# The second half of a two-layer perceptron in float16 parts, with its setup and weight splitting moved and a tile stage reordered

## The chip, the core and the metric

The kernel runs on one core of a Trainium2 chip. The metric is the device time of one execution in microseconds (us). TensorE (PE) multiplies matrices, VectorE (DVE), ScalarE (ACT) and GpSimd (POOL) work on elements, SyncE (SP) issues DMAs; ACT and POOL issue some too.

## The reference

Four residual stages on x of 8 batches x 256 rows x 1024 columns, each on a layer norm of x and gated by a tanh. Cut to what matters:

```
q = conv1(x, to_q_w, to_q_b); k = conv1(source, to_k_w, to_k_b); v = k
k = einsum('bdm,mk->bdk', k, proj_k); v = einsum('bdm,mk->bdk', v, proj_k)
scores = einsum('bdhn,bdhk->bhnk', qh, kh) / DH ** 0.5        # 16 heads of 16, 128 landmarks
prob = softmax(scores)
msg = conv1(einsum('bhnk,bdhk->bdhn', prob, vh), merge_w, merge_b)
h = conv1(concatenate([x, msg]), mlp_w1, mlp_b1)               # 512 -> 512
h = relu(batch_norm(h))
return conv1(h, mlp_w2, mlp_b2)                                # 512 -> 256

x = x + tanh(g_xattn[0]) * L0_xattn(layernorm(x), ctx)         # the function above
x = x + tanh(g_ffn[0]) * (layernorm(x) @ identity.T)
x = x + tanh(g_xattn[1]) * L1_xattn(layernorm(x), ctx, ctx)    # linear attention, 8 heads
x = x + tanh(g_ffn[1]) * L1_ffn(layernorm(x))                  # quantized gate, up, down
```

## The kernel before

**Phase 1, attention.** Every engine's program is written out by hand as a software pipeline over steps s = -2 to 9, each of 16 beats k. Step s does for batch s the scores (`ps`), their exponentials (ACT, `PT`) and the weighing of the values (`pv`); for batch s+2 the projections (`pj`) in beats 0 to 6; for batch s+1 the maxima of its scores, four beats ahead (`pm`, and DVE's `NMAX`, L936); for batch s-1 layer 1 of the perceptron in beats 8 to 15, and for batch s-2 layer 2 in beats 0 to 7 (both in banks `pw`). Queues run in order, and semaphores tie the engines together.

Layer 1 has two parts. The x part is already in float16 parts: weights and data are each split into a high part (a cast) and a low part (what the cast lost), and three products (high x high, high x low, low x high; `PRODUCTS`) take the place of one in float32. The weights are `W1P`, the data `XW`. The message part (`W1M`, `MSG`) and layer 2 (`W2T`, `H`) are float32 products. One float32 product is two records of PE in the trace.

**The chain of the messages.** The last weighing of batch s-1 falls into beat 1 of step s. Its sums go through memory to `SUMS`; DVE inverts them in beat 4 (`invert`, L952); SP stores the inverses and loads them back as `INV`, broadcast over partitions (`inverses`, L331 and L336); DVE multiplies the messages with them in beat 7 (`scale`, L958, both halves of the rows); PE's message products of beat 8 wait for that. Around it DVE works off, in the order of the beats, `NMAX`, the low parts of the queries (L926), the residual (L968) and the key parts (L917, L919). POOL casts the high x parts (L1105, L1110) and adds a bias to the residual (L1116).

**Setup and weights.** `W1P`, `W1M` and the constants of batch norm are made on DVE in step -1 (`layer_top`, `merged_constants`; L790 to L829). The weights of phase 2 are read in 20 lots, once to be measured (7 lots in each of steps 0 to 2, their maxima shared through memory in step 3) and again to be split into float16 parts (8 lots in step 6, 4 in step 7, 8 in step 8).

**Phase 2, tiles.** 16 tiles of 128 rows x 1024. In the round of tile s PE multiplies by the identity weights (`t_pa<-IT,t_XT`, 48 products in two halves), sums keys and values, turns the quantized data of tile s-1 (`turn_q`), multiplies down for tile s-2, gate for s-1, turns x of tile s+1, multiplies up for s-1, does the linear attention of s, turns the exponentials of s+1 (`turn_e`) and turns the result back (`turn_back`, in bank `t_pa`). DVE reads that bank to make `t_XB` (L1678); the identity product of the next tile takes the same bank. `t_YD` (L1748) reads the down product's bank. All of PE's products are recorded at one line, L369 in phase 1 and L1296 in phase 2.

## Time and profile before

| what | us |
|---|---|
| median of three runs (lowest, highest) | 1309.3 (1305.7, 1310.79) |
| the profiled execution | 1307.84 |
| its span in the trace | 1306.0 |
| PE busy in it | 1110.0 (85%) |
| DVE busy | 799.0 (61%) |
| ACT busy | 565.8 (43%) |
| POOL busy | 250.7 (19%) |
| attention begins step 0 at, step 2 at, step 6 at, ends at | 119.33, 249.21, 551.46, 756.88 |

The span is what the trace covers; 1.84 us of the profiled execution lie around it. The profiled execution is 1.46 us under the median. Engine shares are means over stages that differ, so the stages are read one by one. In the view of stretches a row gives the stretch, its length, the busy time of PE, of PE's weight loads (PEld), DVE, ACT and POOL with the number of instructions, the mean granted clock of PE as a share of full speed, the DMA share and GB/s. In a timeline a row gives start, duration, engine, line, operation, tiles, shapes and count, and in brackets the idle time ahead of it with what ended it.

### The profile page before, as it was taken

The page shows a single profiled execution, that of the slowest core. Times are in us where ns is not written, and L with a number is a line of the kernel's source. Part 1 is how long each engine was busy: PE and PEld are TensorE (multiplying, and loading weights), DVE is VectorE, ACT ScalarE, POOL GpSimd, SP SyncE. Part 2 cuts the span into 40 slices and gives each one's busy share as a digit, 9 for nine tenths or more (in the row PEclk, how much of TensorE's full clock was granted, in tenths as well). Part 3 has the DMA queues.
Part 4 walks back from the last instruction along what each step waited for, and adds up shares of the span by engine and source line. Part 5 has one row for each costly group of instructions (what it writes and reads, how often), then busy time and mean ns, then how long its engine had stood idle before and what let it go on. Part 6 is the DMA issues. An engine that isn't in the chain of part 4 may idle for free. (4 is left out here: it accounts for less than half of the span.)

```text
span 1306.0 us, 15524 instructions
## 1 busy us (share of the span) xinstructions
PE 1110.0 (85%) x5598; PEld 568.8 (44%) x5598; DVE 799.0 (61%) x1508; ACT 565.8 (43%) x814; POOL 250.7 (19%) x201
## 2 busy tenths in 40 slices
PE   3385678999979999989796956999999999999965
PEld 3153243544435454433232434555555555555532
DVE  4577767585745647273403326777777777777762
ACT  0111545555534555546551314454544444454441
POOL 3002021210201111020202002233222222323321
PEclk8686989999989999999897978999999999999987
DMA  6442765746373534454433351111211111221000
GB/s 191 123 137 74 259 198 180 215 144 201 108 240 117 166 118 132 136 148 170 133 113 93 113 171 65 49 65 65 81 65 65 65 65 65 82 80 66 33 16 33
DMA packets 77403, 151.51 MB, mean 116 GB/s; under 512 B 28752, under 2 KB 33488, under 8 KB 76304
## 3 DMA queue, kind: packets, MB, share of 16 engines
q1 hardware_dynamic: 59360, 95.71, 23.4%
q10 hardware_dynamic: 12096, 33.58, 7.4%
q0 software_dynamic: 5872, 21.24, 5.1%
q8 instruction: 45, 0.74, 0.2%
q14 instruction: 30, 0.25, 0.1%
HBM read 106.45 MB, written 44.04 MB: 115 GB/s over the span
## 5 line engine op out<-in xcount | busy, mean ns | idle before, releaser
L936 DVE TENSOR_REDUCE NMAX<-pm 128x4 f32<-128x512 f32 x256 | 164.1, 683 | 174.3 <-PE pm L369 173.8
L671 ACT ACTIVATE PT<-ps,SCALE 128x512 f32<-128x512 f32 x256 | 161.0, 681 | 106.5 <-PE ps L369 106.4
L1296 PE MATMUL t_pa<-IT,t_XT 128*128 128x512 f16 x768 | 169.7, 381 | 9.9 <-DVE t_XB L1678 9.9
L369 PE MATMUL pw<-MSG,W1M 128*128 128x512 f32 x256 | 132.1, 641 | 25.8 <-DVE MSG L958 25.8
L369 PE MATMUL pm<-WU,IT 128*128 128x256 f16 x512 | 86.1, 289 | 43.4 <-DMA IT<-q_parts 24.7
L369 PE MATMUL pw<-H,W2T 128*128 128x512 f32 x256 | 119.9, 599 | 2.5 <-ACT H L690 2.4
L1296 PEld LDWEIGHTS t_pa<-IT,t_XT 128*128 128x128 f16 x768 | 74.5, 98 | 100.9 <-issue 14.8
L1551 POOL TENSOR_TENSOR t_RSTD<-t_VE,t_MHALF 128x1 f32<-128x1 f32 x48 | 33.8, 705 | 336.6 <-DVE t_VE L1596 336.6
L690 ACT ACTIVATE H<-pw,HBIAS,HSCALE 128x512 f32<-128x512 f32 x64 | 49.8, 778 | 108.8 <-PE pw L369 108.7
L369 PE MATMUL pw<-XW,W1P 128*128 128x512 f16 x384 | 96.5, 389 | 0.3
L369 PE MATMUL ps<-IT,KE 128*128 128x512 f16 x256 | 79.3, 387 | 18.3 <-ACT PT L671 7.2
L369 PEld LDWEIGHTS pm<-WU,IT 128*128 128x128 f16 x512 | 48.7, 101 | 85.2 <-issue 32.3
L369 PEld LDWEIGHTS pw<-MSG,W1M 128*128 128x128 f32 x256 | 47.1, 201 | 86.2 <-issue 57.1
L369 PEld LDWEIGHTS pw<-H,W2T 128*128 128x128 f32 x256 | 46.1, 190 | 55.0 <-issue 52.6
L369 PEld LDWEIGHTS pw<-XW,W1P 128*128 128x128 f16 x384 | 38.3, 101 | 72.8 <-issue 41.2
L369 PE MATMUL pv<-PT,VA 128*32 128x512 f32 x512 | 68.7, 609 | 0.0
L1296 PE MATMUL t_pw<-WG,t_QT 128*128 128x512 f16 x256 | 60.2, 390 | 8.7 <-DVE t_YD L1748 8.7
L1296 PE MATMUL t_pw<-WD,t_QTI 128*128 128x512 f16 x256 | 62.3, 399 | 4.9 <-ACT t_QTI L1425 4.9
L1296 PE MATMUL t_pw<-WU,t_QT 128*128 128x512 f16 x256 | 57.9, 379 | 0.0
L369 PE MATMUL pj<-WG,WQP 128*128 128x512 f16 x168 | 42.6, 391 | 14.9 <-DVE WG L861 11.3
L1466 ACT ACTIVATE t_XBF<-t_XB,t_NMR,t_RSTD 128x1024 bf16<-128x1024 f32 x16 | 19.8, 1240 | 81.1 <-DVE t_NMR L1600 81.1
L369 PEld LDWEIGHTS ps<-IT,KE 128*128 128x128 f16 x256 | 23.6, 98 | 66.4 <-issue 39.8
(225 smaller groups left out, 1776.5 us busy)
## 6 DMA issues: line engine op xcount, KB each, us to landing
head_messages<-MU SPq DMA_DIRECT2D x64, 256.0 KB, 3.3
WG<-in_ctx_t ACTq DMA_DIRECT2D x8, 1024.0 KB, 5.0
WD<-in_x ACTq DMA_DIRECT2D x8, 1024.0 KB, 6.9
q_parts<-WD SPq DMA_DIRECT2D x32, 256.0 KB, 2.9
IT<-q_parts SPq DMA_DIRECT2D x64, 128.0 KB, 2.8
XR<-in_x ACTq DMA_DIRECT2D x8, 1024.0 KB, 7.1
MSG<-head_messages SPq DMA_DIRECT2D x16, 512.0 KB
x<-XR ACTq DMA_DIRECT2D x16, 512.0 KB, 4.3
```

What stands on the lines that cost most here:

```text
L369: return nc.tensor.matmul(dst, l, r, start=first, stop=last, **kw)
L671: nc.scalar.activation(PT[:, g % 2, 2 * j + e, :], ps[e][:], ACT.Exp, scale=SCALE[:, b % 3:b % 3 + 1]).then_inc(ps_read[e], 1)
L690: nc.scalar.activation(H[:, o, half * HALF:(half + 1) * HALF], pw[i][:], ACT.Relu, bias=HBIAS[:, o:o + 1], scale=HSCALE[:, o:o + 1]).then_ ...
L936: nc.vector.tensor_reduce(NMAX[:, t:t + 2, 2 * p:2 * p + 2], pm[i][:].rearrange("p (t e k) -> p t e k", t=2, k=LAND), AX_X, ALU.max, negat ...
L1296: return nc.tensor.matmul(dst, l, r, start=first, stop=last, **kw)
L1466: nc.scalar.activation(XBF[:], XB[:, t % 2, :], ACT.Identity, bias=NMR[:, Q_OF:Q_OF + 1], scale=RSTD[:, Q_OF:Q_OF + 1]).then_inc(xbf_done, 1)
L1551: nc.gpsimd.tensor_tensor(RSTD[:, k:k + 1], VE[:, k:k + 1], MHALF[:], ALU.pow).then_inc(rstd[k], 1)
```

## The change

Four things, by what they do:

1. **Products.** The message part of layer 1 and all of layer 2 are made of three float16 products each, like the x part. The high parts are cast on POOL (`high_messages`, two of 128x1024 for a batch, into `INV`'s bytes as `MH`; `high_hidden`, eight of 128x512 into `HH`); the low parts are subtracted on DVE (`low_messages`, two; `low_hidden`, eight) and put into every second float16 of `MSG` and `H` (views `MSGL`, `HL`). PE's message products now wait for `low_messages` of their half. DVE scales the messages by halves of the columns, one in beat 6 and one in beat 7. Powers of two that keep the parts in range come from bounds for each batch (`batch_scales`, ten small DVE operations in beat 14), and the inverted sums get one more multiplication.
2. **Setup.** The layer setup moves from step -1 into steps 0 and 1 on DVE and PE and grows by the bounds and the parts of the two new weights.
3. **Weights.** Lots are measured five to a step in steps 1 to 4 and shared in step 5; 12 lots are split in step 7, from beat 2, in four stages laid into `IT`; the 8 lots of `IT` in step 8, in `PT`.
4. **Tile stage.** PE turns the exponentials between the two halves of the tile's own identity product, does the linear attention before the up product, and turns the result back through bank `t_pb`; DVE's `weigh` and `add_e` (`t_YD`) are cut in two and moved forward.

```diff
             def layer1(b, u, part):
...
-                if u == 0:
-                    pe.wait_ge(msg_scaled, CH * (b + 1))
+                if o == 0:
+                    pe.wait_ge(msg_low, 2 * b + half + 1)
                 for c in range(CH):
-                    last = mm(pw[i][:], W1M[:, c, o * P:(o + 1) * P], MSG[:, c, half * HALF:(half + 1) * HALF], False, c == CH - 1)
+                    parts = (MH[:, half, c, :], MSGL[:, c, half * HALF:(half + 1) * HALF])
+                    for k, (w, m) in enumerate(PRODUCTS):
+                        last = mm(pw[i][:], W1MP[:, w, c, o * P:(o + 1) * P], parts[m], False, c == CH - 1 and k == 2)
...
             def layer2(b, u, part):
...
                 for k in (2 * part, 2 * part + 1):
-                    last = mm(pw[i][:], W2T[:, k, oc * P:(oc + 1) * P], H[:, k, half * HALF:(half + 1) * HALF], k == 0, k == HC - 1)
+                    for j, (w, h) in enumerate(PRODUCTS):
+                        last = mm(pw[i][:], W2P[:, w, k, oc * P:(oc + 1) * P], (HH[:], HL)[h][:, k, half * HALF:(half + 1) * HALF], k == j == 0, k == HC - 1 and j == 2)
...
+            def low_messages(b, half):
+                if here(b):
+                    dve.wait_ge(msg_high, 2 * b + half + 1)
+                    n = slice(half * HALF, (half + 1) * HALF)
+                    nc.vector.tensor_tensor(MSGL[:, :, n], MSG[:, :, n], MH[:, half], ALU.subtract).then_inc(msg_low, 1)
+
+            def low_hidden(b, u):
+                if here(b):
+                    half, o = divmod(u, HC)
+                    dve.wait_ge(h_high, 2 * HC * b + u + 1)
+                    n = slice(half * HALF, (half + 1) * HALF)
+                    nc.vector.tensor_tensor(HL[:, o, n], H[:, o, n], HH[:, o, n], ALU.subtract).then_inc(h_low, 1)
...
+            def high_messages(b, half):
+                if here(b):
+                    pool.wait_ge(msg_scaled, 2 * b + half + 1)
+                    nc.gpsimd.tensor_copy(MH[:, half], MSG[:, :, half * HALF:(half + 1) * HALF]).then_inc(msg_high, 1)
...
-        MEASURE, SCALE_STEP, LOT_BEAT = 7, 3, 8
+        MEASURE, SCALE_STEP, LOT_BEAT = 5, 5, 8
...
-        SPLITS = ((BATCH - 2, 4, (*WG_LOTS, *WD_LOTS)), (BATCH - 1, 4, (*WU_LOTS,)), (BATCH, 7, (*IT_LOTS,)))
+        EARLY = (*WG_LOTS, *WD_LOTS, *WU_LOTS)
+        SPLITS = ((BATCH - 1, 2, EARLY), (BATCH, 7, (*IT_LOTS,)))
...
                     nc.vector.reciprocal(SUMS[:], SUMS[:]).then_inc(inverse, 1)
+                    dve.wait_ge(inverse, 2 * b + 1)
+                    nc.vector.tensor_scalar(SUMS[:], SUMS[:], SV[:, b:b + 1], None, ALU.mult).then_inc(inverse, 1)
...
                     beat(s, k)
-                    if s == -1 and k == 7:
-                        layer_top()
-                    if s == -1 and k == 9:
+                    if s == SETUP and k == 8:
+                        setup_magnitudes()
+                    elif s == SETUP and k == 11:
                         merged_constants()
+                    elif s == SETUP and k == 14:
+                        layer_tops()
+                    elif s == SETUP and k == 15:
+                        layer_units()
+                        batch_scales(0)
+                        batch_scales(1)
+                        layer_parts(W1)
+                    elif s == SETUP + 1 and k == 2:
+                        layer_parts(W1_LOWER)
+                    elif s == SETUP + 1 and k == 5:
+                        layer_parts(W2)
```

DVE's rows in a full step from the inverted sums to the end of beat 8, before (L952 is `invert`, L926 `query_low`, L968 the residual, L958 `scale`):

```order
L952 RECIPROCAL SUMS<-SUMS 128x128
L936 TENSOR_REDUCE NMAX<-pm 128x2x2 x2
L926 TENSOR_TENSOR WD<-WD 128x512
L936 TENSOR_REDUCE NMAX<-pm 128x2x2 x2
L968 SCALAR_TENSOR_TENSOR XR<-pw,GATE,XR 128x512
L926 TENSOR_TENSOR WD<-WD 128x512
L936 TENSOR_REDUCE NMAX<-pm 128x2x2 x2
L926 TENSOR_TENSOR WD<-WD 128x512
L958 TENSOR_TENSOR MSG<-MSG,INV 128x1024 x2
L936 TENSOR_REDUCE NMAX<-pm 128x2x2 x2
L968 SCALAR_TENSOR_TENSOR XR<-pw,GATE,XR 128x512
```

The same place with the change (L1073 is the added multiplication, L1080 `scale`, L1086 `low_messages`):

```order
L1071 RECIPROCAL SUMS<-SUMS 128x128
L1073 TENSOR_SCALAR SUMS<-SUMS,SV 128x128
L1055 TENSOR_REDUCE NMAX<-pm 128x2x2 x2
L1045 TENSOR_TENSOR WD<-WD 128x512
L1055 TENSOR_REDUCE NMAX<-pm 128x2x2 x2
L1103 SCALAR_TENSOR_TENSOR XR<-pw,GB,XR 128x512
L1045 TENSOR_TENSOR WD<-WD 128x512
L1080 TENSOR_TENSOR MSG<-MSG,INV 128x2x512
L1055 TENSOR_REDUCE NMAX<-pm 128x2x2 x2
L1045 TENSOR_TENSOR WD<-WD 128x512
L1080 TENSOR_TENSOR MSG<-MSG,INV 128x2x512
L1086 TENSOR_TENSOR MSG<-MSG,INV 128x2x512
```

Two scalings stood next to each other behind beat 7's maxima and PE waited for the second; now the first stands ahead of these maxima and a subtraction behind the second scaling is what PE waits for.

PE's rows in a round of the tile stage, before:

```order
L1296 MATMUL t_pa<-IT,t_XT 128x512 x48
L1296 MATMUL t_pv<-t_CT,t_ET 128x128 x8
L1296 MATMUL t_pw<-EYEH,t_QIN 128x128 x4
L1296 MATMUL t_pb<-EYEH,t_QI 128x128 x8
L1296 MATMUL t_pw<-WD,t_QTI 128x512 x16
L1296 MATMUL t_pb<-EYEH,t_QI 128x128 x8
L1296 MATMUL t_pw<-WG,t_QT 128x512 x16
L1296 MATMUL t_pb<-EYE,t_XN 128x128 x8
L1296 MATMUL t_pw<-WU,t_QT 128x512 x16
L1296 MATMUL t_pv<-t_KV,t_EQ 128x132 x8
L1296 MATMUL t_pb<-EYE,t_ECX 128x128 x8
L1296 MATMUL t_pa<-EYE,t_WEIGHED 128x128 x8
```

The same round with the change:

```order
L1478 MATMUL t_pa<-IT,t_XT 128x512 x24
L1478 MATMUL t_pb<-EYE,t_ECX 128x128 x8
L1478 MATMUL t_pa<-IT,t_XT 128x512 x24
L1478 MATMUL t_pv<-t_CT,t_ET 128x128 x8
L1478 MATMUL t_pw<-EYEH,t_QIN 128x128 x4
L1478 MATMUL t_pb<-EYEH,t_QI 128x128 x8
L1478 MATMUL t_pw<-WD,t_QTI 128x512 x16
L1478 MATMUL t_pb<-EYEH,t_QI 128x128 x8
L1478 MATMUL t_pw<-WG,t_QT 128x512 x16
L1478 MATMUL t_pb<-EYE,t_XN 128x128 x8
L1478 MATMUL t_pv<-t_KV,t_EQ 128x132 x8
L1478 MATMUL t_pw<-WU,t_QT 128x512 x16
```

`t_ECX` (the turned exponentials) moved from the end of the round before into the identity product, the linear attention (`t_KV,t_EQ`) moved ahead of the up product (`WU`), and the turn of `t_WEIGHED`, which stands next in both, goes to `t_pb`.

## Rows read from the trace of the kernel before

**Rows 1.** The view of stretches: length, busy time by engine (count), PE's clock, DMA share, GB/s.

```profile
119.33:249.21 129.88, 102.88 (x549) 49.77 (x549) 90.15 (x147) 65.95 (x108) 23.68 (x28) 0.90 0.66 210
249.21:551.46 302.25, 295.05 (x1401) 137.75 (x1400) 175.97 (x302) 150.05 (x236) 39.30 (x33) 0.99 0.49 151
551.46:756.88 205.42, 177.69 (x625) 70.60 (x623) 76.06 (x83) 90.94 (x128) 30.19 (x30) 0.92 0.41 128
756.88:1306.00 549.12, 476.72 (x2752) 276.69 (x2752) 383.91 (x824) 245.11 (x320) 142.22 (x97) 0.95 0.19 66
```

**Rows 2.** The page's groups of instructions: the message part of layer 1.

```profile
L369 PE MATMUL pw<-MSG,W1M 128*128 128x512 f32 x256 | 132.1, 641 | 25.8 <-DVE MSG L958 25.8
```

**Rows 3.** The timeline of PE in step 3, from 379.43 us.

```profile
379.43 1.88 PE L369 MATMUL pw<-MSG,W1M 128*128 128x512 f32 x4
381.15 1.46 PE L369 MATMUL pw<-XW,W1P 128*128 128x512 f16 x6
382.45 0.59 PE L369 MATMUL ps<-IT,KE 128*128 128x512 f16 x2
```

**Rows 4.** The view of stretches: steps 3 and 4, and a piece of step 3.

```profile
322.44:405.00 82.56, 75.90 (x351) 35.09 (x350) 43.87 (x79) 37.51 (x59) 11.78 (x11) 0.96 0.51 153
405.00:478.23 73.23, 73.05 (x351) 34.20 (x350) 42.67 (x74) 37.52 (x59) 9.03 (x7) 1.00 0.50 155
366.40:373.23 6.83, 5.62 (x9) 2.05 (x10) 3.01 (x5) 0.78 (x1) 0.00 (x0) 0.50 0.65 215
```

**Rows 5.** The timeline of DVE in step 4 (from 405.00 us).

```profile
430.66 0.94 DVE L952 RECIPROCAL SUMS<-SUMS 128x128 f32<-128x128 f32 x1
...
438.34 1.29 DVE L936 TENSOR_REDUCE NMAX<-pm 128x4 f32<-128x512 f32 x2 [1.34 <-PE pm L369]
439.54 0.68 DVE L926 TENSOR_TENSOR WD<-WD 128x512 f16<-128x512 f32 x1
440.36 2.36 DVE L958 TENSOR_TENSOR MSG<-MSG,INV 128x1024 f32<-128x1024 f32 x2
```

**Rows 6.** The timeline of SP's queue in step 4.

```profile
431.68 0.33 SPq L331 DMA_DIRECT2D inverse_sums<-SUMS  x1
433.23 0.59 SPq L336 DMA_DIRECT2D INV<-inverse_sums  x1
```

**Rows 7.** The timeline of PE at three places, steps 3, 4 and 6.

```profile
367.61 3.78 PE L369 MATMUL pw<-MSG,W1M 128*128 128x512 f32 x4 [6.58 <-DVE MSG L958]
...
443.43 1.88 PE L369 MATMUL pw<-MSG,W1M 128*128 128x512 f32 x4
...
583.47 1.19 PE L369 MATMUL ps<-IT,KE 128*128 128x512 f16 x2 [4.76 <-ACT PT L671]
```

**Rows 8.** The timeline of DVE, the same operation in steps 1 and 4.

```profile
198.04 2.00 DVE L919 SCALAR_TENSOR_TENSOR KHL<-KF,KUP,KHL 128x256 f16<-128x256 f32 x1
...
428.52 0.49 DVE L919 SCALAR_TENSOR_TENSOR KHL<-KF,KUP,KHL 128x256 f16<-128x256 f32 x1
```

**Rows 9.** The timeline of POOL in step 1.

```profile
194.96 1.04 POOL L1110 CAST XW<-INV 128x1024 f16<-128x1024 f32 x1 [6.74 <-DVE INV L875]
195.97 3.79 POOL L1116 TENSOR_TENSOR XR<-XR,B2G 128x1024 f32<-128x1024 f32 x2
```

**Rows 10.** The timeline of DVE in step -1.

```profile
97.16 0.29 DVE L799 TENSOR_REDUCE W1UNIT<-ps 128x1 f32<-128x128 f32 x1 [6.30 <-PE ps L369]
```

**Rows 11.** The view of stretches: one tile of the second phase.

```profile
985.05:1015.96 30.91, 29.00 (x173) 16.98 (x174) 23.86 (x52) 15.25 (x20) 8.92 (x6) 1.00 0.19 69
```

**Rows 12.** The timeline of PE in that tile.

```profile
997.45 0.61 PE L1296 MATMUL t_pb<-EYEH,t_QI 128*128 128x128 f16 x8
...
1003.11 3.61 PE L1296 MATMUL t_pw<-WG,t_QT 128*128 128x512 f16 x16 [0.67 <-DVE t_YD L1748]
...
1015.96 1.24 PE L1296 MATMUL t_pa<-IT,t_XT 128*128 128x512 f16 x5 [0.58 <-DVE t_XB L1678]
```

**Rows 13.** The timeline of ACT in that tile.

```profile
996.04 1.15 ACT L1476 ACTIVATE t_QI<-t_XS,t_NMAGIC 128x1024 f16<-128x1024 f32 x1
```

More of the change, by code:

```diff
@@ L132, in attention_phase @@
         WQ = H[:, CH:HC, D:2 * D]
-        W1DIAG = H[:, CH, HID:HID + P]
+        W2T = H[:, CH:HC, HID:N].rearrange("p a (b n) -> p a b n", b=2)
+        W1ABS = [MSG[:, :, i * HID:(i + 1) * HID] for i in range(2)]
+        DIAGS = INV[:, 0:5 * P].rearrange("p (i q) -> p i q", i=5)
         BQB = XW[:, 0].rearrange("p c n -> p (c n)").bitcast(F32)[:, 0:D]
@@ L829, in merged_constants @@
                 nc.vector.tensor_scalar(B2G[:], B2[:], GATE[:, 0:1], None, ALU.mult).then_inc(bn2, 1)
+                i, n = pj_place["setup", "sums", 0]
+                dve.wait_ge(done, n + 1)
+                for i in range(2):
+                    nc.vector.tensor_tensor(ROWSUM[:, i], ROWSUM[:, i], HSCALE[:], ALU.mult).then_inc(bn2, 1)
+                dve.wait_ge(bn2, 8)
+                nc.vector.scalar_tensor_tensor(ROWSUM[:, 0], ROWSUM[:, 0], -1.0, ROWSUM[:, 0], ALU.mult, ALU.max).then_inc(bn2, 1)
@@ new lines, in merged_constants, with layer_tops @@
+                nc.vector.tensor_reduce(TOPS[:, 3:4], ROWSUM[:, 0], AX_X, ALU.max).then_inc(bn2, 1)
+                dve.wait_ge(bn2, 13)
+                dve.wait_ge(w_set, 7)
+                for i in range(5):
+                    nc.vector.tensor_scalar(DIAGS[:, i], EYE[:], TOPS[:, i:i + 1], None, ALU.mult).then_inc(w_set, 1)
+            def layer_tops():
+                bank, done = projected("setup", "tops", 0)
+                nc.vector.tensor_reduce(PTOP[:], bank[:].rearrange("p (i q) -> p i q", i=4), AX_X, ALU.max).then_inc(done, 1)
@@ new lines, in beat @@
+            def beat(s, k):
+                if k in (0, 1):
+                    high_x(s + 2, k)
+                if k in (1, 3):
+                    high_xw(s - 1, k // 2)
+                elif k == 4:
+                    add_bias(s - 1)
+                elif k in (6, 7):
+                    high_messages(s - 1, k - 6)
+                elif k >= 8:
+                    high_hidden(s - 1, k - 8)
+                if k == 13:
+                    root(s + 3)
+                measure = k - LOT_BEAT
+                if 0 <= measure < len(measured_in(s)):
+                    fetch(measured_in(s)[measure] + 2)
+                if s == SCALE_STEP and k == 5:
+                    share_maxima()
+                for step, first, of_step in SPLITS:
+                    if s == step and 0 <= k - first - 1 < len(of_step):
+                        i = split_order.index(of_step[k - first - 1]) + 4
+                        if (i < len(EARLY)) == (step == BATCH - 1):
+                            fetch_again(i)
+                if s == BATCH - 1 and k == 1:
+                    for i in range(4):
+                        fetch_again(i)
+                elif s == BATCH and k == 2:
+                    for i in range(4):
+                        fetch_again(len(EARLY) + i)
```

426 lines of the change are left out of this document (258 added, 168 removed).

## The prediction

> **What bounds the kernel now.** The page's shares are means, so I first cut the span into stretches [rows 1]. There PE's busy time is to be read against the length, then the clock. In steps 2 to 5 PE is busy 295.05 of 302.25 us at a clock of 0.99: PE is the bound. In steps 0 and 1 it is busy 102.88 of 129.88, in steps 6 to 9 177.69 of 205.42, in the tiles 476.72 of 549.12: there, waits count as well. Single steps show how firm the bound is [rows 4]: step 4 has 73.05 busy of 73.23, step 3 is 9.33 longer. The timeline of PE shows why [rows 7]: in step 3 it waited 6.58 for the scaled messages. After that wait the granted clock was 0.50 for 6.83 us, the lower level of 1.2 GHz [rows 4]; so the wait came with 82.56 - 73.23 - 6.58 = 2.75 more. Step 6's wait of 4.76 is followed by slow products too (1.19 for two `ps` products) [rows 7].
>
> The full steps hold their bound by little. In step 4 DVE's scaling ended at 440.36 + 2.36 = 442.72, and the message products began at 443.43: 0.7 us of slack [rows 5, 7]. Whatever makes PE faster ahead of that place, or the chain longer, turns into a wait.
>
> **The products.** A pair of float32 products takes 381.15 - 379.43 = 1.72 us from start to start; the six float16 products that replace it, 382.45 - 381.15 = 1.30 [rows 3]. The page counts 256 records of the message part [rows 2], four to a pair, so 64 pairs; layer 2 has as many. A pair saves 0.42 to 0.43: 128 x 0.425 = 54.4 us in all, 16 x 0.425 = 6.8 in a full step, half of it (layer 2) ahead of the wait for the messages and half (layer 1) behind it. The float16 rows read data that lie side by side, the new low parts every second element. No row has that: from below it costs nothing, from above the price of float32, 1.72/4 = 0.43 for a product instead of 1.30/6 = 0.217. I take nothing, by the nearest row (also float16), and keep the other end as rival D.
>
> **The chain of the messages in a full step.** PE comes to the message products at 443.43 - 405.00 = 38.4 before; with layer 2 faster by 3.4, at 35.0. When are the messages ready? The inversion began 25.7 into step 4 and the scaling 9.7 later, of which 440.36 - 433.23 = 7.1 are the load of `INV` [rows 5, 6]. DVE is paced by PE, so four faster beats bring the inversion 1.7 forward. The multiplication with `SV` adds 0.3 (an estimate from the 0.29 of a 128x128 operation [rows 10]). And the key parts now come while POOL still adds the bias, a collision that the trace shows: the same key operation took 2.00 in step 1 beside POOL's addition and 0.49 in step 4 [rows 8, 9]. It costs between 0 and 1.5; I take 0.5. So `INV` is there 25.7 - 1.7 + 0.3 + 0.5 + 9.7 = 34.5 into the step (34.0 to 35.5). Then DVE needs scaling 1.2, maxima 1.3, a query part 0.7, scaling 1.2 and the first subtraction 1.2, 5.4 with some overlap; before, 2.36 (half of it is one scaling, and I give the subtraction as much) [rows 5]. POOL's cast, 1.04 by its like [rows 9], lies beside the maxima. Messages at 39.9, PE at 35.0: a wait of 4.9 where there was none. Waits of 4.76 and 6.58 were followed by the half clock, so 2 to 2.75 come on top. A full step is then 73.1 - 6.8 + 4.9 + 2.5 = 73.7, against 73.23: **what the products save, the chain and the clock take back.** The casts and subtractions of `H` have beats 9 to 15, where DVE has room, and layer 2 needs them only in the next step.
>
> In step 5 the maxima are shared, as in step 3 before, and the wait of 6.58 grows by 4.9: 66.3 + 11.5 + 2.75 = 80.5. Steps 2 to 5: 3 x 73.7 + 80.5 = 301.6 against 302.25 [rows 1], -0.6; ends -14 (a wait of 3 and a full clock in each) and +6 (`INV` at 35.5, the clock lost longer).
>
> The Trainium skill has a rule that speaks against the change: by "SBUF — State Buffer", section "Who interferes with whom", a DVE instruction with two inputs in SBUF contends with a GpSimd instruction that reads SBUF, and the one that comes second is blocked for the whole instruction. The row of 2.00 against 0.49 agrees. All ten new subtractions of a batch are of that kind, and POOL has ten new casts; taken at its word this is rival E.
>
> **Setup.** In step -1 DVE waited 6.30 for PE at 97.16 and then made the layer constants [rows 10]. With these gone step 0 could start some 14 us earlier (6.3 and an estimated 8 of work); the load of the next x lies right behind, so I count 11. In exchange DVE gets some 20 operations on 128x512 to 128x1024 elements at 0.7 to 1.2 [rows 5] and 40 small ones at about 0.2 [rows 10] in steps 0 and 1: 27 us, an estimate. PE stood 129.88 - 102.88 = 27 in them [rows 1]. With all of it hidden there the end is -11, with all of it on the path 27 - 14 = +13; the waits are partly of DVE's making, so I take -5.
>
> **Steps 6 to 9.** 24 pairs of layer 1 behind waits save 10.2, step 9's eight of layer 2 3.4; three longer chains give 9 back. Step 6's wait of 4.76 [rows 7] and the slow clock behind it go with its eight lots, 7; step 7 splits 12 lots instead of four, +4. Sum -8; ends -16 and 0.
>
> **Tile stage.** A round takes 30.91, with PE busy 29.00 [rows 11]. PE waits 0.58 for `t_XB` and 0.67 for `t_YD` [rows 12], and 0.66 in smaller pieces. The first goes, since the turned result has another bank; the second, since `t_YD` comes in two halves and earlier. What is late next: the quantized data. ACT had them at 996.04 + 1.15 = 997.19, and PE turned them at 997.45 [rows 12, 13], a slack of 0.26. The addition that makes `t_XB` comes some 1.6 later against the identity product (the up product and two DVE operations now stand right ahead of it; an estimate from their places), the turn 1.1 later through `t_ECX`: a new wait of about 0.3, which covers half of the small ones. The round becomes 29.0 + 0.5 = 29.5, -1.35. Of 13 rounds: -18 (ends -7, if only `t_XB`'s wait goes, and -25, PE's busy time alone).
>
> **Sum.** 1307.84 (the profiled execution; span 1306.0) - 0.6 - 5 - 8 - 18 = 1276. The median is 1.5 above that execution: 1277.
>
> **Rivals.**
> A. *The gain of the products stays.* If messages come in time in every step, all 54.4 are kept: 1309 - 54 - 18 - 5 - 3 (the lots) = 1229. For it speaks that a faster PE also paces DVE; against it the slack of 0.7.
> B. *The setup is on the path* with its whole 13: 1277 + 18 = 1295. For it: DVE carries most of steps 0 and 1 alone.
> C. *The tile stage gains nothing*, because the wait for quantized data grows to what went: 1277 + 18 = 1295. For it: the slack of 0.26.
> D. *Strided low parts cost a float32 product each.* 256 x 0.213 = 54.5 us more on PE. In a full step that is 6.8, of which 3.4 fill the wait and 2.5 are the half clock that goes with it; with 1 in each of four steps and 11 in the others, 1292. By the Trainium skill, "SBUF — State Buffer", section "Specifications (TRN2)", full bandwidth needs two hits in each line of 16 bytes; every second float16 has four, and D falls away. No run here shows it yet.
> E. *The other side: DVE and POOL shut each other out.* DVE's 42.67 in a full step [rows 4] grow by 2.4 (messages), 5.4 (hidden), 1.8 (small) and 6.0 (lots) to 58, POOL's 9.03 to about 15. If no two run beside each other that is 74 for a PE of 66, and the wait of 4.9 and its 2.5 stay: 81, +7.7 in steps 2 to 5 and an estimated +4 in four others: 1277 + 47 = 1324. It decides from 5 us a step in eight steps on. Against it: most of DVE's work is maxima and residuals out of PE's banks, which the row of 2.00 does not concern.
>
> **How the numbers follow.** 0.5% is 6.5 us, about what a measurement of this kernel can tell from no change. The forecast, 1262 to 1292, has 0.53; A 0.10, B 0.08, C 0.16, D 0.06, E 0.07. Faster by over 0.5% (under 1302.8): the forecast, A and most of B, C and D, 0.85; within it the rest of these and a little of E, 0.09; slower 0.06. The range reaches halfway into A and over B, C and D: 1245 to 1301.
>
> **What would show it.** Right: groups of six float16 products at 1.30 in both layers; PE waits of 4 to 6 us for the messages in every full step with a clock of 0.50 behind; steps of 73 to 74; rounds of 29.3 to 29.6 without a wait for `t_XB`. Wrong: no such wait (A), step 2 later than 249 (B), rounds over 30.5 (C), groups of 1.7 and more (D), subtractions and casts at twice their length all over the step (E).

## The result and the profile after

The changed kernel takes 1296.8 us (median of 8 runs, 1293.0 to 1301.3), the kernel before 1310.1 beside it (8 runs, 1305.7 to 1315.1): a ratio of 0.9901, interval 0.9878 to 0.9924. It is 1% faster. The forecast was 1277, a gain of 32; the gain is 13, at a time inside the range (up to 1301). The profiled execution took 1292.97, its span is 1291.2.

The same four stretches as in [rows 1], now with the change (columns as there):

```profile
107.80:253.92 146.12, 118.80 (x624) 60.88 (x625) 110.69 (x230) 66.66 (x109) 24.43 (x25) 0.86 0.46 141
253.92:554.93 301.01, 275.36 (x1529) 128.40 (x1530) 228.41 (x395) 149.68 (x236) 82.88 (x82) 0.95 0.56 167
554.93:759.42 204.49, 152.09 (x737) 59.31 (x735) 108.84 (x127) 90.06 (x128) 57.65 (x64) 0.89 0.42 134
759.42:1291.20 531.78, 471.42 (x2752) 274.59 (x2752) 383.12 (x824) 243.08 (x320) 142.16 (x97) 0.95 0.19 69
```

| term | forecast | measured |
|---|---|---|
| setup (when step 2 begins) | -5 | 249.21 to 253.92: **+4.7** |
| steps 2 to 5 | -0.6 | 302.25 to 301.01: -1.2 |
| steps 6 to 9 | -8 | 205.42 to 204.49: **-0.9** |
| tiles | -18 | 549.12 to 531.78: -17.3 |

Two terms hold and two do not. What the reader should see in steps 2 to 5 is a PE that has 275.36 us of work in place of 295.05 in a stretch that is only 1.2 shorter: the saved time stands there as idle time.

**The products** do what was forecast, strided low parts included. The page's groups of both layers (busy, mean ns of one, idle ahead):

```profile
L394 PE MATMUL pw<-INV,W1MP 128*128 128x512 f16 x256 | 94.0, 409 | 49.1 <-DVE MSG L1086 49.1
L394 PE MATMUL pw<-HH,W2P 128*128 128x512 f16 x256 | 84.3, 378 | 0.0
L394 PE MATMUL pw<-MSG,W1MP 128*128 128x512 f16 x128 | 53.5, 418 | 0.0
L394 PE MATMUL pw<-H,W2P 128*128 128x512 f16 x128 | 49.6, 388 | 0.0
```

`H` and `MSG` are the operands with every second element; they take 388 and 418 ns beside 378 and 409 for data side by side. In step 4 at the full clock six products take 427.98 - 426.66 = 1.32 us from start to start in layer 2 and 450.14 - 448.81 = 1.33 in the message part, for 1.30. Rival D falls. That agrees with the Trainium skill, "SBUF — State Buffer", section "Specifications (TRN2)". But 49.1 us of waiting stand ahead of the message products, where 25.8 stood [rows 2].

**A full step.** The timelines of DVE and then of PE in step 4, which begins at 401.39:

```profile
426.24 0.95 DVE L1071 RECIPROCAL SUMS<-SUMS 128x128 f32<-128x128 f32 x1
...
436.27 1.22 DVE L1080 TENSOR_TENSOR MSG<-MSG,INV 128x1024 f32<-128x1024 f32 x1 [4.51 <-DMA INV<-inverse_sums]
...
439.21 1.22 DVE L1080 TENSOR_TENSOR MSG<-MSG,INV 128x1024 f32<-128x1024 f32 x1
440.35 1.30 DVE L1086 TENSOR_TENSOR MSG<-MSG,INV 128x1024 f16<-128x1024 f32 x1
```

```profile
438.25 0.90 PE L394 MATMUL pm<-WU,IT 128*128 128x256 f16 x4 [1.47 <-DVE NMAX L1055]
441.71 0.61 PE L394 MATMUL pw<-INV,W1MP 128*128 128x512 f16 x1 [2.56 <-DVE MSG L1086]
```

`INV` is there 34.9 into the step (forecast 34.5), the first low part 440.35 + 1.30 - 401.39 = 40.3 (39.9). PE waits 1.47 + 2.56 = 4.0 (4.9); the first of the two is for maxima that stand behind the first scaling in DVE's order. The view of stretches, for step 4 and for the piece behind the wait:

```profile
401.39:475.21 73.82, 69.16 (x382) 32.20 (x383) 58.98 (x104) 37.25 (x59) 20.20 (x20) 0.95 0.58 174
440.08:446.90 6.82, 5.19 (x13) 1.88 (x14) 5.75 (x7) 0.78 (x1) 3.25 (x3) 0.50 0.75 233
```

73.82 against 73.23 before [rows 4] and 73.7 forecast, with a granted clock of 0.50 (the level of 1.2 GHz) over 6.82 us. Steps 2 to 5 are 74.2, 73.3, 73.8 and 79.7 long.

**Setup.** PE in step 0, by its timeline:

```profile
132.79 3.70 PE L394 MATMUL pw<-H 128*128 128x512 f32 x8
...
146.22 1.21 PE L394 MATMUL pm<-WU,IT 128*128 128x256 f16 x4 [5.77 <-DVE NMAX L1055]
147.22 3.41 PE L394 MATMUL pj<-BM,H 128*128 128x2 f32 x16
150.49 6.97 PE L394 MATMUL pj<-ONES,MSG 128*128 128x2 f32 x32
...
166.67 0.39 PE L394 MATMUL pm<-WU,IT 128*128 128x256 f16 x2 [3.46 <-DVE NMAX L1055]
...
176.89 0.59 PE L394 MATMUL ps<-IT,KE 128*128 128x512 f16 x2 [1.50 <-issue]
```

The same step before, at its two longest waits; the last row of each view is the first product of step 1, and the wait ahead of it counts to step 0:

```profile
164.13 1.01 PE L369 MATMUL pm<-WU,IT 128*128 128x256 f16 x4 [10.55 <-DMA IT<-q_parts]
...
178.97 1.01 PE L369 MATMUL ps<-IT,KE 128*128 128x512 f16 x2 [5.86 <-issue]
```

The eight records of `pw<-H` are the merged weights. Twenty-four float32 products of two columns, 48 records, hold PE for 157.32 - 147.22 = 10.1 us (157.32 is its next start), and two waits for DVE's maxima stand around them. The first of these ends behind a run of setup operations on DVE that begins at 138.39. Steps 0 and 1 by the view of stretches, and the piece of low clock:

```profile
107.80:176.89 69.09, 55.22 (x291) 32.03 (x291) 44.51 (x102) 29.77 (x50) 4.26 (x4) 0.82 0.36 111
176.89:253.92 77.03, 63.59 (x334) 28.85 (x335) 66.18 (x130) 36.88 (x59) 20.16 (x21) 0.89 0.55 169
143.12:160.19 17.07, 13.97 (x66) 11.49 (x66) 7.39 (x11) 1.26 (x2) 0.00 (x0) 0.50 0.17 36
```

Step 0 begins 11.5 earlier (forecast 11) and then is 9.4 longer (59.65 before), step 1 is 6.8 longer (70.23 before). The products of two columns run at 0.50 from end to end.

**Steps 6 to 9.** PE's busy time fell by 177.69 - 152.09 = 25.6, its idle time rose by 24.7. Where it went, by PE's timeline in steps 6, 7 and 8:

```profile
584.57 1.11 PE L394 MATMUL pm<-WU,IT 128*128 128x256 f16 x4 [4.05 <-DVE NMAX L1055]
587.45 0.61 PE L394 MATMUL pw<-INV,W1MP 128*128 128x512 f16 x1 [1.76 <-DVE MSG L1086]
...
659.78 0.61 PE L394 MATMUL pw<-INV,W1MP 128*128 128x512 f16 x1 [15.72 <-DVE MSG L1086]
...
723.67 0.61 PE L394 MATMUL pw<-INV,W1MP 128*128 128x512 f16 x1 [18.96 <-DVE MSG L1086]
```

The same products before, the first of the message part in each of the three steps:

```profile
585.30 3.36 PE L369 MATMUL pw<-MSG,W1M 128*128 128x512 f32 x4
...
651.02 3.78 PE L369 MATMUL pw<-MSG,W1M 128*128 128x512 f32 x4 [5.84 <-DVE MSG L958]
...
712.03 3.78 PE L369 MATMUL pw<-MSG,W1M 128*128 128x512 f32 x4 [10.01 <-DVE MSG L958]
```

The waits in steps 7 and 8 were 5.84 and 10.01 (the other two of the 25.8 in [rows 2] are 6.58 [rows 7] and 3.36). In step 6 there was none: by DVE's timeline the messages were ready at 580.27 + 2.36 = 582.63, 2.7 ahead:

```profile
580.27 2.36 DVE L958 TENSOR_TENSOR MSG<-MSG,INV 128x1024 f32<-128x1024 f32 x2 [3.93 <-DMA INV<-inverse_sums]
```

With the change, in step 6 the wait of 4.76 for `PT` [rows 7] is gone, and 1.31 + 4.05 + 1.76 = 7.1 behind DVE's chain are new. SP's queue in step 7, before and with the change, and the row of DVE that waits for it with the change:

```profile
635.66 0.32 SPq L331 DMA_DIRECT2D inverse_sums<-SUMS  x1
639.68 0.60 SPq L336 DMA_DIRECT2D INV<-inverse_sums  x1
```

```profile
636.87 0.33 SPq L358 DMA_DIRECT2D inverse_sums<-SUMS  x1
646.93 0.59 SPq L361 DMA_DIRECT2D INV<-inverse_sums  x1
```

```profile
654.08 1.23 DVE L1080 TENSOR_TENSOR MSG<-MSG,INV 128x1024 f32<-128x1024 f32 x1 [14.58 <-DMA INV<-inverse_sums]
```

The load of line 361 is issued when the store of 64 KB has landed, 10.05 later; before, 4.00. In step 8 the store lands in 9.04; before, in 4.94.

**Tile stage.** One tile by the view of stretches, and the largest of PE's waits in it by its timeline:

```profile
979.88:1009.51 29.63, 28.74 (x174) 16.79 (x172) 23.80 (x52) 15.12 (x20) 8.93 (x6) 1.00 0.21 72
```

```profile
993.64 0.62 PE L1478 MATMUL t_pb<-EYEH,t_QI 128*128 128x128 f16 x8 [0.36 <-ACT t_QI L1656]
```

29.63 against 30.91 [rows 11] and 29.5 forecast. The waits for `t_XB` and `t_YD` [rows 12] are gone, and the new one is the wait for the quantized data that the prediction named: 0.36 (about 0.3).

### The profile page after: what moved, and what is told of

Same layout as the page of the kernel before. It is cut to its first block and busy times, and to the rows that moved or that the text cites. A ratio compares the mean times of both kernels' runs of the same rounds, so it can differ in the third digit from the quotient of the medians.

```text
span 1291.2 us, 16429 instructions
## 1 busy us (share of the span) xinstructions
PE 1068.5 (83%) x5888; PEld 553.2 (43%) x5888; DVE 897.5 (70%) x1708; ACT 563.2 (44%) x814; POOL 322.6 (25%) x281
## 5 line engine op out<-in xcount | busy, mean ns | idle before, releaser
L1478 PE MATMUL t_pa<-IT,t_XT 128*128 128x512 f16 x768 | 172.5, 381 | 1.5 <-DVE t_XT L1822 1.5
L394 PE MATMUL pm<-WU,IT 128*128 128x256 f16 x512 | 89.3, 292 | 61.2 <-DVE NMAX L1055 40.7
L394 PE MATMUL pw<-INV,W1MP 128*128 128x512 f16 x256 | 94.0, 409 | 49.1 <-DVE MSG L1086 49.1
L741 ACT ACTIVATE H<-pw,HBB,HSB 128x512 f32<-128x512 f32 x64 | 49.8, 778 | 129.1 <-PE pw L394 128.8
L394 PE MATMUL pw<-XW,W1P 128*128 128x512 f16 x384 | 99.5, 397 | 1.9 <-DVE XR L1103 1.9
L394 PEld LDWEIGHTS pm<-WU,IT 128*128 128x128 f16 x512 | 46.8, 101 | 110.6 <-issue 49.1
L1299 POOL CAST HH<-H 128x512 f16<-128x512 f32 x64 | 45.5, 711 | 173.9 <-ACT H L741 173.9
L394 PE MATMUL pw<-HH,W2P 128*128 128x512 f16 x256 | 84.3, 378 | 0.0
L1093 DVE TENSOR_TENSOR H<-H,HH 128x512 f16<-128x512 f32 x64 | 51.6, 806 | 33.4 <-POOL HH L1299 33.4
L394 PEld LDWEIGHTS pw<-INV,W1MP 128*128 128x128 f16 x256 | 26.1, 102 | 104.1 <-DVE MSG L1086 51.9
L1080 DVE TENSOR_TENSOR MSG<-MSG,INV 128x1024 f32<-128x1024 f32 x16 | 20.3, 1274 | 63.7 <-DMA INV<-inverse_sums 63.7
L394 PE MATMUL pj<-WG,WQP 128*128 128x512 f16 x168 | 44.4, 404 | 17.3 <-DVE WG L978 11.3
```

What stands on the lines that cost most here:

```text
L394: return nc.tensor.matmul(dst, l, r, start=first, stop=last, **kw)
L741: nc.scalar.activation(H[:, o, half * HALF:(half + 1) * HALF], pw[i][:], ACT.Relu, bias=HBB[:, b, o:o + 1], scale=HSB[:, b, o:o + 1]).then ...
L1080: nc.vector.tensor_tensor(part, part, INV[:, half * HALF:(half + 1) * HALF].unsqueeze(1).to_broadcast([P, CH, HALF]), ALU.mult).then_inc(m ...
L1093: nc.vector.tensor_tensor(HL[:, o, n], H[:, o, n], HH[:, o, n], ALU.subtract).then_inc(h_low, 1)
L1299: nc.gpsimd.tensor_copy(HH[:, o, n], H[:, o, n]).then_inc(h_high, 1)
L1478: return nc.tensor.matmul(dst, l, r, start=first, stop=last, **kw)
```

## The experiments

Where only one run was made, its total says little (the kernel before spreads over 9 us), and the lengths of the steps in its profile are compared. Profiles in which a step's code is the same differ, too: step 4 has 72.6 to 74.2 in e1, e2, e5, e6, e13, e14 and e15, step 7 66.2 to 68.4 and steps 6 to 9 202.5 to 204.5 in e1, e6 and the changed kernel. "Now" is the changed kernel. Kernels with a ratio were timed against the kernel before.

**e1: the setup back in step -1, with its growth** (the parts of `W1M` and `W2`, which follow a step later, then stand in step 0).

```diff
-        AHEAD, CONSTS, SETUP = 4, 9, 0
+        AHEAD, CONSTS, SETUP = 4, 9, -1
...
```

> Layer setup moved back into step -1, all else as changed. Theory 'place' (the loss of steps 0 and 1 comes from where the setup now lies: DVE's bursts make the maxima late, PE waits and the clock falls): step 0 starts at about 122, steps 0 and 1 take about 57 and 70, and step 2 starts at 250 or before (253.92 with the change), 4 us or more faster. Rival 'size' (the setup has grown, and its 22 us of DVE work cost about the same wherever they stand): step 0 starts at 130 to 138, and step 2 at 256 to 262, 2 to 8 us slower.

Step 0 began at 129.66 and took 58.63, step 1 73.04, step 2 began at 261.33. That is what the rival, "size", had. Where the setup of before stood, the kernel with the growth loses 261.33 - 249.21 = 12.1, 10.3 of it ahead of step 0, and the move wins 7.4 of it back. In step 0 PE's wait of 10.62 for the stored queries is there again, as in the kernel before (10.55); with the change it is gone: it hides a part of the moved work.

**e6: without the 16 products (32 records) of sums.**

```diff
-                for i in range(2):
-                    for o in range(HC):
...
-                            last = mm(bank[:, at:at + 2], W1ABS[i][:, c, o * P:(o + 1) * P], ONES[:, 0:2], c == 0, c == CH - 1)
+                last = mm(bank[:, 2 * HC:6 * HC], W1ABS[1][:, 0, 0:P], ONES[:, 0:4 * HC])
```

> 32 of the 48 products of two columns in the setup (the row sums of the weights' magnitudes for the bounds) are left out; one product of 16 columns stands in their place, so the bounds are not those of the weights. Theory 'PE's own setup is on the path' (the 48 products took 10.2 us of PE in step 0, at the half clock, with no gap): step 0 becomes 62 to 64 instead of 69.1. Rival 'DVE alone holds step 0' (PE would wait for the maxima anyway): step 0 stays over 67.

Step 0 took 63.33 (now 69.09) and step 2 began at 248.87 (253.92). The tiny products are on the path: 5.8 us of the setup. The waits of 5.77 and 3.46 for the maxima stayed.

**e3: the weights' maxima stored and loaded later.**

```diff
-                if s == SCALE_STEP and k == 5:
-                    share_maxima()
+                if s == SCALE_STEP and k == 9:
+                    store_maxima()
+                if s == SCALE_STEP and k == 15:
+                    load_maxima()
...
```

> The maxima of the weights are stored in beat 9 of step 5 and loaded in beat 15, the scales made in step 6. Theory 'the small store holds the inverses back' (the store of 512 single numbers delays the store of the inverses, which took 7.91 to land instead of 1.52): step 5 becomes like the steps before it, 73.3 to 74.2 instead of 79.7, the whole 5.5 to 6.5 us faster. Rival (POOL's wait in that place, or DVE's own order): step 5 stays above 77, or POOL's casts of the hidden layer come late instead and step 5 or 6 loses as much.

Step 5 took 73.24 (79.71), and the store of the inverses landed in 1.52. The long step is the maxima's exchange, as the prediction had it.

**e4: both scalings behind the maxima of beat 7.**

```diff
-                    scale(s - 1, 0)
                 elif k == 7:
                     query_low(s + 2, 3)
+                    scale(s - 1, 0)
                     scale(s - 1, 1)
```

> Both scalings and the first subtraction stand behind the maxima and the query part of beat 7, which DVE can work off while it waits for the inverses. Theory 'DVE's order' (of the 5.4 us between the inverses' landing and the messages, 2 are maxima and a query part that need not stand there): messages in step 4 at 38.5 to 39.0 instead of 40.25, PE's waits of 1.47 and 2.56 become 2.4 to 2.9 in one piece, steps 2 to 4 are 1 to 2 us shorter each, the whole 6 to 12 us faster. Rival (POOL's cast, now beside the second scaling, shuts it out, and the clock falls anyway): messages at 40 or later and steps within 0.5 us.

Step 4 took 72.86 with a wait of 3.96 in one piece in place of 1.47 and 2.56, and that length lies among those of the kernels that keep the order. Where the first scaling stands by itself decides nothing that one profile could show.

**e8: the message part in float32 again, layer 2 in float16.**

```diff
-                    parts = (MH[:, half, c, :], MSGL[:, c, half * HALF:(half + 1) * HALF])
-                    for k, (w, m) in enumerate(PRODUCTS):
-                        last = mm(pw[i][:], W1MP[:, w, c, o * P:(o + 1) * P], parts[m], False, c == CH - 1 and k == 2)
+                    last = mm(pw[i][:], W1M[:, c, o * P:(o + 1) * P], MSG[:, c, half * HALF:(half + 1) * HALF], False, c == CH - 1)
...
```

> The message part of layer 1 is float32 again (its weights kept in the space of the parts), without casts and subtractions; layer 2 stays in parts, all else as changed. Theory 'the chain and the clock take back what the products save': PE has 3.4 us more in a full step, but the first half of the messages is ready at 36.1 instead of 40.25 into the step, the wait falls from 4.0 to about 1.5 and the clock stays up; full steps take 71 to 72.5 instead of 73.3 to 74.2, and the whole is 8 to 14 us faster than the change. Rival 'PE's products set the step': full steps take 76 to 78, and the whole is 15 to 25 us slower than the change.

1292.9 us, ratio 0.9885 (0.9859 to 0.9912). Step 4 by the view of stretches:

```profile
404.17:477.31 73.14, 70.20 (x367) 32.76 (x366) 55.63 (x102) 37.52 (x59) 16.49 (x18) 1.00 0.60 177
```

PE has 1 us more to do than now, and the step is 0.7 shorter at a clock of 1.00. The 71 to 72.5 of the expectation did not come: of the waits for the chain 0.84 is left, but 1.48 for the residual stands beside it, and steps 2 to 5 are 78.32, 73.48, 73.14 and 81.60 long. By its ratio the kernel can't be told from the changed one (0.9878 to 0.9924). Converting the message part wins nothing: casts and low parts take back as much as the shorter products give.

**e7: the attention of before with the new tile stage.** The edit joins the two files at the end of phase 1.

> Attention as before, the tile stage as changed. Theory 'the parts add' (the traces give -17.3 to the tile stage, and +4.7, -1.2 and -0.9 to the three stretches of attention): 17 us faster than the kernel before, so about 1292 to 1294, and faster than the whole change. Rival 'the attention part gains too, and one trace misled' : 8 us faster at most.

1291.5 us, ratio 0.9879 (0.9848 to 0.9911). Steps 2 to 5 are 73.23, 81.45, 73.23 and 73.23 long. The tile stage alone gives the whole gain; the attention part, whose products were to spare PE 54 us by the prediction, brings nothing.

**e9: the chain in another order.** DVE makes the first low part ahead of the second scaling, and PE does the next group's x part ahead of the first message part.

```diff
+                    scale(s - 1, 0)
+                    residual(s - 2, 3)
+                    low_messages(s - 1, 0)
                     scale(s - 1, 1)
-                    low_messages(s - 1, 0)
...
+                    if k == 8:
+                        layer1(s - 1, 1, 0)
                     layer1(s - 1, k - 8, 1)
-                    if k < 15:
+                    if 8 < k < 15:
```

> DVE's beat 7 becomes: maxima, query part, first scaling, last residual, first subtraction, second scaling; so POOL's cast lies beside an operation out of PE's bank, and the subtraction comes right behind it. PE does the x part of layer 1's second group ahead of the first group's message part. Theory 'the wait for the messages and the half clock behind it are what the full steps lose': messages at about 38.5 into the step instead of 40.25, 1.3 us of PE's wait filled, the wait about 2 instead of 4.0; full steps take 70 to 71.5 instead of 73.3 to 74.2, and the whole is 12 to 20 us faster than the change. Rival 'the wait only moves' (to the residual's bank or to the second half's messages in beat 12): steps above 72.5 and the whole within 4 us.

1287.9 us, ratio 0.9802 (0.9776 to 0.9827). By PE's timeline in step 4 the wait of 4.0 has shrunk to 0.80 + 0.33, and another stands four beats later:

```profile
437.96 1.47 PE L394 MATMUL pw<-XW,W1P 128*128 128x512 f16 x6 [0.80 <-DVE XR L1105]
439.75 0.39 PE L394 MATMUL pw<-INV,W1MP 128*128 128x512 f16 x1 [0.33 <-DVE MSG L1088]
...
463.37 1.01 PE L394 MATMUL pm<-WU,IT 128*128 128x256 f16 x4 [8.72 <-DMA IT<-q_parts]
```

Step 3, without the new wait, takes 72.16 (70 to 71.5 expected); step 2, where it is 6.12, 77.55, and step 4 79.44. The next thing late is the stored queries, beside the lots' loads. Elsewhere the order wins more: step 1 takes 73.92 (77.03 now), and steps 6 to 9 193.0 (204.5), though the store of the inverses in step 7 still takes 8.83. Which of the two orders does that, DVE's or PE's, was not told apart.

**e10, e11, e12: e9 with e3 and e2 (below), and the lots measured from beat 8, 11 or 0 on.**

```diff
-        MEASURE, SCALE_STEP, LOT_BEAT = 5, 5, 8
+        MEASURE, SCALE_STEP, LOT_BEAT = 5, 5, 0
```

> The order of DVE and PE as in the run before, the maxima shared in beats 9 and 15 of step 5, and lots 4 to 11 of step 7 held until the inverses are loaded. If the three losses are separate, the gains add: 6 for the maxima, 4 for the lots and what the order gives (12 to 20 by its theory): 1266 to 1276, a ratio of 0.968 to 0.975 to the kernel before. If they share a cause, less than the best single one plus 3.

> The best version so far, and the five lots of steps 1 to 4 are measured in beats 11 to 15 instead of 8 to 12, so that they are loaded behind the store of the next queries. In the run before last PE waited 6.1 and 8.7 in beat 12 of steps 2 and 4 for the queries' parts, whose store took 10.5 to land instead of 4.3. Theory 'lots crowd the queries': these waits fall under 3, steps 2 and 4 to 72 to 74, and the ratio to 0.962 to 0.970. Rival 'the x loads crowd them' (2.5 MB of x in the same stretch, which stay): waits of over 5 stay, and the ratio is within 0.003 of 0.977.

> As the run beside it, but with the lots measured in beats 0 to 4, beside the loads of the messages and in front of the inversion in DVE's order. Theory 'lots crowd the queries': no wait of over 3 in beat 12 either, but the inversion comes 1 to 4 us later (a maximum of 1.2 in each of the beats ahead of it), so full steps take 73 to 76 and the ratio is 0.968 to 0.980. Rival 'the x loads crowd them': waits of over 5 in beat 12 as before, ratio 0.98 or above.

| kernel | us | ratio | steps 2 to 5 |
|---|---|---|---|
| e10, beat 8 | 1284.1 | 0.9770 (0.9742 to 0.9799) | 81.93, 73.37, 80.27, 75.17 |
| e11, beat 11 | 1280.0 | 0.9767 (0.9736 to 0.9798) | 75.53, 72.99, 72.19, 75.17 |
| e12, beat 0 | 1279.7 | 0.9767 (0.9727 to 0.9808) | 73.83, 72.30, 70.08, 72.66 |

The waits for the queries (8.28 and 9.49 in e10) are the lots' doing: they go when the lots move to other beats. The ratios expected of e10 and e11 (0.968 to 0.975, 0.962 to 0.970) did not come; in e11 PE's idle time ahead of steps 2 and 4 is 3.89 and 3.62 (2.65 and 1.86 in e10). All three beat both kernels, e12 by 2.3% against before. The three cannot be told apart by their intervals. Step 4 of e12 shows what the float16 products can give when the waits are small: 70.08, with PE busy 66.90 at a clock of 1.00.

**e2: four lots of step 7 stay, eight wait for the inverses.**

```diff
-        SPLITS = ((BATCH - 1, 2, EARLY), (BATCH, 7, (*IT_LOTS,)))
+        SPLITS = ((BATCH - 1, 4, EARLY), (BATCH, 7, (*IT_LOTS,)))
...
+                    if i == 4:
+                        pool.wait_ge(inv_in, 16 * (BATCH - 1))
```

> In step 7 the splits begin in beat 4 and lots 4 to 11 are not fetched before the inverses of that step have been loaded back. Theory 'lots in the way' (the store of the inverses took 10.05 us to land because lots were being loaded beside it): it lands within 4 us, PE's wait for the messages in step 7 falls from 15.7 to about 9, and the step from 68.4 to 60 to 63; the whole is 5 to 8 us faster. Rival 'the chain itself' (the slow subtraction of 5.15 beside POOL and the longer chain of casts made the wait): the wait stays over 13 and the time within 2 us.

Step 7 took 62.68 (68.35), steps 6 to 9 200.6 (204.5); but the store still took 9.06 and PE still waited 15.63. It looked as if the lots were not what holds up the store: the four that are left had landed by 633.2, 2 us before it was issued (635.23).

**e5: the message loads on ACT's queue in steps 6 to 8.**

```diff
-                    for c in range(CH):
+                    for c in range(CH if b < BATCH - 3 else 0):
...
+                if k == 3 and BATCH - 3 <= s - 1 < BATCH:
+                    messages_load(s - 1)
```

> In steps 6 to 8 the two loads of the messages are issued on ACT's queue instead of SP's, so that the store and the load of the inverses on SP's queue no longer stand behind them. Theory 'one queue, in order' (with the change the store of the inverses landed 1.9, 3.5 and 0.2 us after the second load of the messages in steps 6, 7 and 8, 3.1, 10.1 and 9.0 after its own issue): the store lands within 3 us in all three, PE's wait in step 7 falls from 15.7 to 7 to 9, and the time by 10 to 16 us. Rival 'the DMA engines are full' (lots and messages take all of them, whatever the queue): the store still takes over 6 us in steps 7 and 8, and the time stays within 3 us.

The stores landed in 4.43, 6.95 and 6.39 (3.1, 10.05, 9.04 now); step 7 took 64.37, step 6 66.63 (64.00), steps 6 to 9 204.5, as now. Over 6 in steps 7 and 8 is the rival's sign, though the stores there are 3 us shorter; nothing is won.

**e13: all 12 lots behind the inverses.**

```diff
-        SPLITS = ((BATCH - 1, 2, EARLY), (BATCH, 7, (*IT_LOTS,)))
+        SPLITS = ((BATCH - 1, 8, EARLY[:8]), (BATCH, 0, EARLY[8:]), (BATCH, 7, (*IT_LOTS,)))
...
+                        pool.wait_ge(inv_in, 16 * (BATCH - 1))
```

> All 12 lots of step 7 are loaded only when the inverses of that step are in INV: the first four from beat 8 on instead of beat 2, eight split in step 7, four in step 8. Theory 'the lots fill the DMA engines': the store of the inverses in step 7, which took 10.05 us to land (and 9.06 with the last eight lots moved away), lands within 5, the sums' load takes about 2.2 instead of 4.64, and PE's wait for the messages falls from 15.7 to 9 or less. Theory 'the message loads themselves and the store of x stand in the way': the store still takes 7 us or more and PE waits 13 or more; step 8 is some us longer for the four lots that it gets.

SP's queue and PE's timeline in step 7:

```profile
643.70 0.33 SPq L358 DMA_DIRECT2D inverse_sums<-SUMS  x1
648.57 0.61 SPq L361 DMA_DIRECT2D INV<-inverse_sums  x1
```

```profile
660.93 0.61 PE L394 MATMUL pw<-INV,W1MP 128*128 128x512 f16 x1 [10.86 <-DVE MSG L1086]
```

The store lands in 4.86, the sums' load takes 2.25 (4.64 now), step 7 58.74. So the store does come late through the lots, namely the first four, 2 MB that POOL issues at 622.16, which e2 had left in their place. The wait did not fall below 9, though: 10.9 stay in step 7 and 15.1 in step 8, and steps 6 to 9 took 200.4, no less than in e2: step 6, the same in both, took 66.72 (64.57 in e2), and what follows step 7, with four lots more, 74.9 (73.3).

**e14 and e15: the message loads behind the store of the inverses,** in e14 alone, in e15 with e13's lots.

```diff
                     sp.dma_start(inv_dram.rearrange("h (q c) -> (h q) c", c=HEADS * N // P), SUMS[:]).then_inc(inv_out, 16)
+                    if b >= BATCH - 3:
+                        messages(b)
```

> In steps 6 to 8 the two loads of the messages (512 KB each) are issued behind the store of the inverses instead of 8 us ahead of it. Theory 'the message loads stand in the way of the store': the store lands within 5 us in steps 7 and 8 (10.05 and 9.04 now); what is won comes back only in part, since the messages are then loaded beside the inverses: PE's waits fall from 15.72 and 18.96 by 2 to 5 each. Theory 'the lots stand in the way': the store still takes 7 us or more in step 7, and the waits get longer, since the message loads end later.

> Both together: all lots of step 7 behind the inverses, and the message loads of steps 6 to 8 behind the store of the inverses. If lots and message loads together hold the store up, it lands within 3 us here in step 7 and PE's wait there is the shortest of the three kernels, 9 us or less. If it still takes over 5, neither is the cause.

In e14 the store lands in 1.74, and then the inverses wait beside 1 MB of messages. DVE's row that needs both, in step 7:

```profile
666.15 1.23 DVE L1086 TENSOR_TENSOR MSG<-MSG,INV 128x1024 f32<-128x1024 f32 x1 [15.83 <-DMA INV<-inverse_sums]
```

The load of `INV` took 16.7 us in place of 7.1, and PE waited 19.51. In e15 the store landed in 1.52, the load took 14.7, PE waited 15.54 where e13 has 10.86: against the expectation not the shortest chain. Steps 6 to 9 took 214.0 and 213.8. What the store wins, the load loses; the 1.5 MB have to pass either way. The four kernels together say what holds up the store: 10.05 with lots and message loads ahead of it, 4.86 without the lots (e13), 1.74 without the message loads (e14), 1.52 without either (e15). It is late where the message loads are ahead of it, and they are later where lots go first.

**e16: e12 with the message loads behind the store.**

> The fastest kernel so far (chain ordered, maxima shared late, lots late, lots measured from beat 0 on; 0.9767 of before) with the message loads of steps 6 to 8 behind the store of the inverses. If the message loads stand in the way of the store, 1 to 4 us are won in each of steps 7 and 8: a ratio of 0.972 to 0.975. If not, 0.977 or more.

1293.3 us, ratio 0.9873 (0.9828 to 0.9918), the wrong way: steps 6 and 7 took 67.64 and 59.44 (59.54 and 59.25 in e12). The messages are better loaded early.

## Why the prediction was right in two terms and wrong in two

**Products, chain, full steps: right.** Every number of the chain came within 1 us, and steps 2 to 5 gave -1.2 for -0.6. So rival A falls. e8 shows the reason alone (the message part wins nothing), e9 and e12 that it is the order of the chain and the lots' transfers that hold the gain back: with these changed a full step takes 70 to 74.

**Tiles: right,** -17.3 for -18, with the new wait where it was expected. e7 shows that this is the whole gain of the change. Rival C falls, though its 1295 lies close to the measured time.

**Setup: wrong, +4.7 for -5.** The step that failed is "27 us of DVE work against 27 us of PE's idle time". Of these 27 it put 6 on the path (-5 in place of -11); 9.4 + 6.8 = 16.2 came to lie there. It priced the moved step on DVE alone. PE's own part was left out: 10.1 us of two-column products at a granted clock of 0.50 and 3.7 for the merged weights. Nor is PE's idle time all to be had: 10.55 us of it are one wait for the queries, and DVE's runs of setup make PE wait 5.77 and 3.46 elsewhere, and 0.62 and 0.90 more. So step 0 gets 10.1 + 3.7 + 9.2 + 1.5 = 24.5 us; it hides the 10.55 and, ahead of step 1, 5.86 - 1.50 = 4.4. That leaves 9.6 where 9.4 was measured. e6 shows 5.8 of it directly. Step 1's +6.8 is the parts, which DVE makes there (66.18 of 77.03 busy), and the longer chain: with the parts a step earlier e1 has 73.04, with the parts in place and the chain in another order e9 has 73.92, so about 4 are the parts and 3 the chain and the clock. Rival B had the setup on the path, too, but for DVE's work alone, and 9.7 of its 18 came.

**Steps 6 to 9: wrong, -0.9 for -8.** Cut at the first message product of each step, the forecast's terms and the traces come to this:

| stretch | forecast | measured |
|---|---|---|
| step 6 to its messages | -7 + 3 = -4 | 33.84 to 32.52: -1.3 |
| from there to step 7 | -3.4 | 34.27 to 31.48: -2.8 |
| step 7 to its messages | +4 + 3 = +7 | 31.45 to 40.85: **+9.4** |
| from there to step 8's messages | -3.4 + 3 = -0.4 | 61.01 to 63.89: **+2.9** |
| from there to the tiles | -3.4 - 3.4 = -6.8 | 44.85 to 35.75: -9.1 |

Two terms failed. The first is "7" for step 6's wait: it goes, as forecast, but the messages had been ready only 2.7 ahead of PE there, so PE comes to them early and waits; 1.3 is won ahead of them in place of 4. It is the same trap that the prediction saw in the full steps. The second is "+4" for the lots, with nothing for step 8: the store of the inverses lands 6.05 later in step 7 and 4.10 later in step 8, 10.2 in place of 4. "Three longer chains give 9 back" held: from the first scaling to the message products step 7 takes 659.78 - 654.08 = 5.7 where it took 2.4, 3.3 more for 3. PE's waits there grew by 7.1, 9.9 and 9.0, 26 us in all, but three times 3.4 of these are layer 2's saving ahead of them, which the prediction rightly left out of its sum. The lots' part shows in e13: without them the messages come 31.1 into step 7, as before (31.45), and PE still waits 10.9, because PE comes earlier. By steps 6 to 9, e13 and e2 win about 4 of 204.5, not much more than profiles of the same code differ, and e9, by its order alone, 11.5. How these 11.5 come about is open.

**Rival E** falls as a bound, though its mechanism is there. DVE is busy 58.98 of 73.82 in step 4 (58 was its estimate). Of the 20 casts and subtractions that the change puts into that step five take longer than their like: one cast of messages 2.03 for 1.04, two casts of `H` 1.18 and 1.19 for 0.61, two subtractions 1.59 and 0.99 for 0.73, 3.3 us in all; and the key parts that were forecast to collide take 1.22 for 0.41. Where POOL works longer it costs more. The cast in step 4, and in step 7 a subtraction that takes 1.22 elsewhere, beside two additions of POOL:

```profile
440.49 2.03 POOL L1291 CAST INV<-MSG 128x1024 f16<-128x1024 f32 x1 [1.90 <-DVE MSG L1080]
```

```profile
630.12 5.15 DVE L998 TENSOR_TENSOR XW<-INV,XW 128x1024 f16<-128x1024 f32 x1
635.19 0.94 DVE L1071 RECIPROCAL SUMS<-SUMS 128x128 f32<-128x128 f32 x1
```

```profile
630.41 3.75 POOL L1276 TENSOR_TENSOR XR<-XR,B2G 128x1024 f32<-128x1024 f32 x2
```

By the Trainium skill, "SBUF — State Buffer", section "Who interferes with whom", the later of the two is blocked for the whole of the other. The cast agrees: it begins 0.14 behind the subtraction of 440.35. The subtraction of 5.15 ends 1.1 behind both additions, but its record begins 0.29 ahead of theirs, so that it was the later one is not shown. And it lies in the chain: the inversion of step 7 stands behind it and began 2.8 after its sums had landed (627.72 + 4.64 = 632.36); it comes 16.3 into the step, 15.1 before, where the same subtraction took 2.54.

What stays open: the 1.5 us between the sum of the stretches (-14.8) and the medians (-13.3), which is within their spread; why step 1 stays at 77 to 79 in e11 and e12, though e9 has 73.92; and how e9 wins what it wins in steps 6 to 9.
